# The last probability tile of each attention step is transposed through HBM blocks and VectorE instead of TensorE, with new program orders

**Trace summary.** The page is one execution under the profiler, slowest core; times in us unless marked ns, Lnnn a source line. Parts: engine busy times, 40 slices in busy tenths (PEclk is TensorE's granted clock), DMA queues, the critical chain, the costliest instruction groups (busy, mean ns, idle before and its releaser), DMA issues.

```text
span 1139.6 us, 20496 instructions
## 1 busy us (share of the span) xinstructions
PE 1103.6 (97%) x6464; PEld 964.2 (85%) x6464; DVE 912.2 (80%) x2664; ACT 758.0 (67%) x2144; POOL 739.8 (65%) x845
## 2 busy tenths in 40 slices
PE   4789999999999999999999999999999999999997
PEld 2578888888888888888888888888888888888885
DVE  8778788877878878887888788787787878878784
ACT  3376676666767667666767667676676766676663
POOL 7675666665767567576676667666676756766651
PEclk9799999999999999999999999999999999999999
DMA  6224223233233323332232422424224322322220
GB/s 230 66 56 128 59 56 112 61 107 75 56 106 95 92 61 79 87 115 55 74 103 49 128 67 46 112 69 117 56 66 112 103 74 66 92 67 66 65 66 28
DMA packets 184588, 94.65 MB, mean 83 GB/s; under 512 B 138016, under 2 KB 171424, under 8 KB 182560
## 3 DMA queue, kind: packets, MB, share of 16 engines
q1 hardware_dynamic: 175264, 59.78, 20.7%
q0 software_dynamic: 9216, 33.56, 9.7%
HBM read 74.44 MB, written 18.87 MB: 82 GB/s over the span
## 4 chain that ended last, share of the span: by engine, by line
PE 93%; DVE 2%; ACT 1%; DMA 1%; issue 1%; POOL 0%; SPq 0%; POOLq 0%; DVEq 0%; ACTq 0%
PE score_ps L405 19%; PE proj_ps L339 13%; PE proj_ps L341 13%; PE proj_ps L340 13%; PE turn_ps L419 12%; PE o_ps L339 7%; PE o_ps L341 6%; PE o_ps L340 6%; PE turn_ps L394 2%; PE score_ps L385 1%; PE turn_ps L462 0%; DMA kv_raw<-kv,rows_now 0%; PE score_ps L451 0%; DVE pt_lo L726 0%; DMA key_rows<-kv_raw 0%
## 5 line engine op out<-in xcount | busy, mean ns | idle before, releaser
L983 POOL TENSOR_SCALAR probs<-probs,row_inv 128x640 f32<-128x640 f32 x256 | 208.1, 816 | 236.6 <-DVE row_inv L748 236.4
L564 ACT ACTIVATE probs<-probs,row_bias,inv_rms 128x640 f32<-128x640 f32 x256 | 235.3, 919 | 86.0 <-DVE row_bias L743 85.5
L559 ACT ACTIVATE pt_hi<-turn_ps 128x512 fp32r<-128x512 f32 x320 | 188.5, 590 | 155.1 <-PE turn_ps L419 155.1
L726 DVE TENSOR_TENSOR pt_lo<-turn_ps,pt_hi 128x512 fp32r<-128x512 f32 x320 | 216.6, 682 | 36.3 <-ACT pt_hi L559 31.9
L736 DVE CUSTOM_DVE_ANT_0 probs<-score_ps,mask 128x640 f32<-128x640 f32 x256 | 209.0, 816 | 9.0 <-PE score_ps L405 1.2
L339 PE MATMUL proj_ps<-wqkv_hi,xt_hi 128*128 128x256 f32 (+1 forms) x512 | 179.7, 351 | 7.1 <-DVE xt_lo L840 7.1
L419 PE MATMUL turn_ps<-const,probs 128*128 128x128 f32 x1280 | 181.5, 272 | 1.4 <-POOL probs L983 1.2
L341 PE MATMUL proj_ps<-wqkv_hi,xt_lo 128*128 128x256 f32 (+1 forms) x512 | 173.9, 340 | 0.0
L340 PE MATMUL proj_ps<-wqkv_lo,xt_hi 128*128 128x256 f32 (+1 forms) x512 | 172.3, 337 | 0.0
L419 PEld LDWEIGHTS turn_ps<-const,probs 128*128 128x128 f32 x1280 | 152.9, 140 | 20.4 <-POOL probs L983 1.4
L339 PE MATMUL o_ps<-pt_hi,v_hi 128*128 128x512 f32 x320 | 132.9, 415 | 6.4 <-DVE pt_lo L726 5.2
(11 more groups left out here) (108 smaller groups left out, 2342.2 us busy)
## 6 DMA issues: line engine op xcount, KB each, us to landing
key_rows<-kv_raw SPq DMA_DIRECT2D x64, 256.0 KB, 2.6
w_raw<-w_qkv SPq DMA_DIRECT2D x7, 1536.0 KB, 6.9
lora_bt<-key_rows SPq DMA_DIRECT2D x128, 64.0 KB, 2.5
down<-key_rows SPq DMA_DIRECT2D x128, 64.0 KB, 2.5
w_raw<-w_o SPq DMA_DIRECT2D x8, 1024.0 KB, 5.3
out<-acc SPq DMA_DIRECT2D x8, 256.0 KB, 2.2
probs<-x_t SPq DMA_DIRECT2D x2, 512.0 KB, 4.9
probs<-x_t SPq DMA_DIRECT2D x1, 1024.0 KB, 10.5
```

Of the source, the lines that this page charges most:

```text
L559: nc.scalar.activation(pt_hi[:, (s.at + k) % 2, :], turn_ps[:, k % 2, :], ACT.Copy).then_inc(p_hi, 1)
L564: nc.scalar.activation(row, row, ACT.Exp, bias=row_bias[:, s.slot, h:h + 1], scale=inv_rms[:, s.slot, h:h + 1], accum_out=row_sum[:, s.slo ...
L726: nc.vector.tensor_tensor(pt_lo[:, slot, :], turn_ps[:, k % 2, :], pt_hi[:, slot, :].bitcast(F32), ALU.subtract).then_inc(p_lo, 1)
L983: nc.gpsimd.tensor_scalar(row, row, row_inv[:, s.slot, h:h + 1], 1.0, ALU.mult, ALU.mult).then_inc(p_scaled, 1)
```

**Old kernel.**

| what | before |
|---|---|
| time, median of 3 runs (range) | 1143.51 us (1141.94 to 1143.95) |
| the profiled execution: time; span | 1141.41 us; 1139.6 us |
| granted TensorE clock, mean | 0.993 of full speed |
| busy: TensorE; VectorE; ScalarE; GpSimd | 97%; 80%; 67%; 65% |
| chain that ended last: TensorE; VectorE; ScalarE; DMA | 93%; 2%; 1%; 1% |
| of the chain: transposes of probabilities (L419) | 12% of the span |
| DMA packets; under 512 B | 184,588; 138,016 |

**Computes.**

```python
x = x + (x @ B[id].T) @ A[id].T                       # per sequence
q, k, v = x @ Wq.T, x @ Wk.T, x @ Wv.T                # 32, 8, 8 heads of 128
q, k = rope(rmsnorm(q, q_norm_w)), rope(rmsnorm(k, k_norm_w))
k_all, v_all = concat(cache[pages], new)              # 512 + 128 rows
scores = q @ k_all.T * SCALE;  scores[cache rows >= length] = -1e30
o = softmax(scores) @ v_all
x = x + o.reshape(b, s, 4096) @ Wo.T
```

**Modification.** Tiles 0 to 3 are still turned by TensorE. Tile 4 (the 128 new keys) is stored from `probs` to HBM (`prob_rows`), loaded back in 32 x 32 blocks over `down`, and turned by VectorE's transpose into `probs_turned` in SBUF; ScalarE makes its upper part from there, and GpSimd, not VectorE, the lower part. The second buffer of the key blocks moves from `down` to a part of `const`. All five programs get a new order. The diff, cut to its core:

```diff
+BY_DMA = 1
+ON_PE = KT + 1 - BY_DMA
-        key_blocks = [lora_bt[:].rearrange("p c n -> p (c n)"), down[:, 0:L]]
+        key_blocks = [lora_bt[:].rearrange("p c n -> p (c n)"), const[:, C_KEY:C_KEY + L]]
+        probs_turned = key_order_at
+        prob_blocks = down[:, 0:BY_DMA * QW]
+        prob_rows = nc.dram_tensor("prob_rows", (P, REP * BY_DMA * P), F32, kind="Internal").ap()
...
# SyncE
                 elif s.at == 1:
-                    sp.wait_ge(up_done, 2 * CH)
+                    sp.wait_ge(keys_ordered, 1)
+            def store_probs(s):
+                sp.wait_ge(p_scaled, s.count(REP, REP))
+                if (s - 1).real:
+                    sp.wait_ge(probs_loaded, (s - 1).count(64, 64))
+                sp.dma_start(prob_rows.rearrange("p (h n) -> p h n", h=REP),
+                             probs[:, s.slot, :, ON_PE * P:NK]).then_inc(probs_stored, 16)
+            def load_probs(s):
+                sp.wait_ge(probs_stored, s.count(16, 16))
+                if (s - 1).real:
+                    sp.wait_ge(p_blocks_turned, (s - 1).count(BY_DMA, BY_DMA))
+                else:
+                    sp.wait_ge(up_done, 2 * CH)
+                rows = prob_rows.rearrange("(a x) (g n) -> x g a n", x=BLOCK, n=P)
+                for j in range(P // BLOCK):
+                    part = slice(j * BLOCK, (j + 1) * BLOCK)
+                    sp.dma_start(prob_blocks[part, :].rearrange("x (g a c) -> x g a c", a=P // BLOCK, c=BLOCK),
+                                 rows[:, :, :, part]).then_inc(probs_loaded, 16)
+                if i.real:
+                    store_probs(i)
+                    load_probs(i)
...
                 if fetched.real:
                     store_keys(fetched)
-                    load_keys(fetched)
...
+                if fetched.real:
+                    load_keys(fetched)
...
# TensorE
             def turn_queries(s):
-                    pe.wait_ge(p_lo, (s - 2).count(5, 4))
+                    pe.wait_ge(p_lo, (s - 2).count(ON_PE, 4))
             def weigh_values(s, k):
-                pe.wait_ge(p_lo, s.count(5, k + 1))
+                if k < ON_PE:
+                    pe.wait_ge(p_lo, s.count(ON_PE, k + 1))
+                else:
+                    pe.wait_ge(p_lo_pool, s.count(BY_DMA, k + 1 - ON_PE))
                 if after.real:
                     scores(after, 2)
+                    scores(after, 3)
                 if i.real:
                     weigh_values(i, 2)
-                if after.real:
-                    scores(after, 3)
-                if i.real:
-                    turn_probs(i, 4)
                 if before.real:
                     out_projection(before)
...
# ScalarE
             def split_probs(s, k):
-                act.wait_ge(p_turned, s.count(5, k + 1))
+                if k < ON_PE:
+                    act.wait_ge(p_turned, s.count(ON_PE, k + 1))
+                else:
+                    act.wait_ge(p_blocks_turned, s.count(BY_DMA, k + 1 - ON_PE))
                 act.wait_ge(pv_done, s.count(5, k - 1))
-                nc.scalar.activation(pt_hi[:, (s.at + k) % 2, :], turn_ps[:, k % 2, :], ACT.Copy).then_inc(p_hi, 1)
+                nc.scalar.activation(pt_hi[:, (s.at + k) % 2, :], turn_ps[:, k % 2, :] if k < ON_PE else probs_turned[:],
+                                     ACT.Copy).then_inc(p_hi, 1)
...
+                if i.real:
+                    split_probs(i, 3)
                 if in_used:
                     split_weights(i.group + 1, 3, i + 2)
-                    split_weights(i.group + 1, 4, i + 2)
+                if ahead.real:
+                    use_q(ahead)
+                if after.real:
+                    exponentials(after, 2)
+                    exponentials(after, 3)
+                if i.real:
+                    split_probs(i, 4)
...
# VectorE
+            def turn_prob_blocks(s, k):
+                if k == ON_PE:
+                    dve.wait_ge(probs_loaded, s.count(64, 64))
+                if s.at or k > ON_PE:
+                    dve.wait_ge(p_lo_pool, s.count(BY_DMA, k - ON_PE))
+                nc.vector.transpose(probs_turned[:].rearrange("p (h n) -> p h n", h=REP),
+                                    prob_blocks.rearrange("p (h t n) -> p t h n", h=REP, t=BY_DMA)[:, k - ON_PE]
+                                    ).then_inc(p_blocks_turned, 1)
...
                 if after.real:
                     invert_sum(after, 2)
                 if i.real:
-                    lo_probs(i, 4)
+                    turn_prob_blocks(i, 4)
+                    lo_probs(i, 3)
                 if after.real:
                     invert_sum(after, 3)
...
                 if ahead.real:
+                    newton(ahead, slice(0, REP), q_guessed, q_newton, q_scale_ready)
                     lo_new_key(ahead)
                     lo_queries(ahead)
...
# GpSimd
+            def lo_probs(s, k):
+                pool.wait_ge(p_hi, s.count(5, k + 1))
+                slot = (s.at + k) % 2
+                nc.gpsimd.tensor_tensor(pt_lo[:, slot, :], probs_turned[:], pt_hi[:, slot, :].bitcast(F32),
+                                        ALU.subtract).then_inc(p_lo_pool, 1)
...
+                if after.real:
+                    scale_probs(after, 0)
+                if ahead.real:
+                    sum_q(ahead)
+                if after.real:
+                    scale_probs(after, 1)
                     scale_probs(after, 2)
+                if i.real:
+                    lo_probs(i, 4)
+                if after.real:
                     scale_probs(after, 3)
                 if ahead.real:
                     lo_keys(ahead)
```

More of the change, by code:

```diff
@@ L228, in program @@
         keys_stored, keys_loaded = sem("keys_stored"), [sem("keys_loaded0"), sem("keys_loaded1")]
+        probs_stored, probs_loaded, p_blocks_turned, p_lo_pool = (
+            sem("probs_stored"), sem("probs_loaded"), sem("p_blocks_turned"), sem("p_lo_pool"))
         blocks_turned, keys_hi, keys_lo = sem("blocks_turned"), sem("keys_hi"), sem("keys_lo")
@@ L315, in body @@
                     wait_weights(sp, 0, IN_PIECES)
+                if i.real:
+                    store_probs(i)
+                    load_probs(i)
+                if i.at == -1:
                     sp.dma_start(w_raw[:, 0:REP * HID], w_o[0]).then_inc(w_loaded, 16)
+                if i.real and i.batch == 1 and i.group + 1 < HK:
+                    wait_weights(sp, i.group, PIECES)
                 if fetched.real:
                     store_keys(fetched)
-                    load_keys(fetched)
                 if i.real and i.batch == 1 and i.group + 1 < HK:
-                    wait_weights(sp, i.group, PIECES)
                     sp.dma_start(w_raw[:], w_qkv[i.group + 1]).then_inc(w_loaded, 16)
@@ L324, in body @@
                     wait_weights(sp, i.group + 1, IN_PIECES)
+                if fetched.real:
+                    load_keys(fetched)
+                if i.real and i.batch == NB - 2 and i.group + 1 < HK:
                     sp.dma_start(w_raw[:, 0:REP * HID], w_o[i.group + 1]).then_inc(w_loaded, 16)
@@ L414, in turn_probs @@
                 elif k < 2:
-                    pe.wait_ge(p_lo, (s - 1).count(5, 5 - k))
+                    pe.wait_ge(p_lo, (s - 1).count(ON_PE, 4 if k else 3))
                 else:
-                    pe.wait_ge(p_lo, s.count(5, k - 1))
+                    pe.wait_ge(p_lo, s.count(ON_PE, k - 1))
                 for h in range(REP):
@@ L490, in body @@
                     q_projection(ahead)
+                if i.real:
+                    weigh_values(i, 1)
                 if i.at == -2:
@@ L493, in body @@
                 if i.real:
-                    weigh_values(i, 1)
                     turn_probs(i, 3)
@@ L615, in body @@
                     split_weights(i.group, 7, i - 2)
-                    split_weights(i.group, 8, i - 2)
                 if i.real:
                     split_probs(i, 0)
+                if i.at == -2:
+                    split_input(1)
+                if out_used_before:
+                    split_weights(i.group, 8, i - 2)
                 if ahead.real:
@@ L625, in body @@
                 if i.at == -2:
-                    split_input(1)
                     act.wait_ge(rope_ready, 1)
@@ L630, in body @@
                     split_weights(i.group + 1, 0, i + 2)
+                if after.real:
+                    exponentials(after, 0)
+                if i.real:
+                    split_probs(i, 2)
+                if after.real:
+                    exponentials(after, 1)
+                if in_used:
                     split_weights(i.group + 1, 1, i + 2)
@@ L633, in body @@
                     split_weights(i.group, 9, i - 2)
[L634 to L638, removed]
                 if in_used:
                     split_weights(i.group + 1, 2, i + 2)
+                if i.at == -2:
+                    keep_residual((4, 6))
                 if i.real:
```

(68 more changed lines are left out.)

**After the run.** Run time went up by 1.8%.

The changed kernel takes 1163.72 us (median of 4 runs, 1160.48 to 1164.08) against 1142.72 us before: a ratio of 1.0177, 95% interval 1.0155 to 1.0198. It is slower by 21 us where about 21 us less were forecast.

What follows compares the result with a forecast made beforehand. TensorE was taken to bound the body (chain on it 93% of the span, busy 97%). 1143.5 - 27.5 for removed transposes + 7 for late last tiles = 1123; forecast 1122 us, 8 in 10 between 1113 and 1135.

Steps and rivals of the forecast that it cites:

- four transposes of 0.43 us per step: TensorE, each of 64 steps: removing four transposes was to save about 0.43 us, 27.5 us in all.
- VectorE swaps a subtraction for a transpose of the same tile: VectorE, each step: one subtraction goes, one transpose of the same tile comes; no time was charged.
- The tight place: GpSimd's added 1.31 us subtraction: last tile's lower part ready at about 535.6, wanted by TensorE at 535.82; 7 us charged.
- 3 us were set aside: Ordinary steps: 3 us counted because the 0.2 us slack before TensorE needs the last tile's lower part will not always hold.
- The 4 us for the seven steps: Seven steps where ScalarE splits projection weights ahead of the exponentials: 4 us counted for the last tile's lower part coming late.
- The transfers through HBM are hidden: Last tile's store and four loads per step: some 8 us, while the tile is turned almost a step later.
- The strongest way to a slower kernel: Exponentials, ScalarE's upper part, GpSimd's lower part 0.75 us late every step, or short packets late: 1164 us; slower had 0.08.
- the full 27.5 us: TensorE: whole saving forecast from removing four transposes per step, about 0.43 us in each of 64 steps.

**Why the prediction was wrong.**

The forecast was 1122 us (1113 to 1135); the kernel took 1163.72 us, 21 us more than before instead of about 21 us less.

**TensorE bounds the kernel, and four transposes of 0.43 us per step leave it.** This held: with one operand of a few small VectorE instructions put in PSUM (the cause named below), the changed kernel's ordinary step took 16.29 us against 16.72 before, 0.43 less, and that kernel took 1129.84 us, 0.9899 of the kernel before. In the changed kernel itself only 0.09 us per ordinary step were left of it.

**"VectorE swaps a subtraction for a transpose of the same tile", with nothing charged for the new order on VectorE.** This is the step that failed. The main cause of the measured time is one moved line on VectorE: the Newton step for the queries' norm (four small instructions that refine ScalarE's guess of 1 / root mean square) now runs at the end of the step, where GpSimd is busy, and its instructions with two SBUF operands wait for GpSimd's: 1236 and 665 ns on 4 columns, where they took 164 ns before. The queries' lower part is late by it, and TensorE waits twice, about 0.17 us each, in every ordinary step; the second step of each group takes 18.4 us with this wait and 16.4 without. With one operand of these instructions in PSUM and the order kept, the time fell by 33.9 us to 1129.84 us, inside the forecast's range; with that one line moved back and nothing else it fell by 21.3 us, to 1142.42 us. Of the other edits, cutting GpSimd's subtraction for the last tile to 16 of 512 columns gave 2.9 us, and two moves of weight pieces cost time. What the prediction should have done for VectorE is what it did for GpSimd: look at which instructions of the two now stand side by side.

**The tight place is the last tile's lower part on GpSimd, 0.2 us of slack, 7 us in all.** The slack in ordinary steps was right (ready at 547.05, used at 547.27), and they show no wait there, where 3 us were set aside. The 4 us for the seven steps in which ScalarE splits projection weights were about right: from the turning of the queries to the matmul behind the last tile's values there are 2.41 us in these steps, 1.83 in an ordinary one, so 4.1 us in all; ahead of the turning they take another 0.22 us each (16.85 against 16.63). The timeline of one of them:

```profile
579.57 1.63 POOL L1021 TENSOR_TENSOR pt_lo<-key_order,pt_hi 128x512 fp32r<-128x512 f32 x1 [0.41 <-ACT pt_hi L600]
...
580.54 0.40 PE L377 MATMUL o_ps<-pt_hi,v_lo 128*128 128x512 f32 x1
...
581.26 0.50 PE L375 MATMUL o_ps<-pt_hi,v_hi 128*128 128x512 f32 x1 [0.32 <-POOL pt_lo L1021]
```

GpSimd's subtraction ends at 581.20 here, and TensorE starts 0.72 us behind its last matmul instead of 0.23. In the second step of each group the same stretch takes 2.11 us, 2.0 us in all, and 1.83 with the operand in PSUM. So this place was priced well in sum, though not for the ordinary steps, and it was not the costly one.

**The transfers through HBM are hidden.** In the steps, yes: 2.6 us for the store and 2.6 us for a load, and VectorE's transpose waits for them once in the whole trace, at the end. At the end the forecast charged nothing. There the tile's way is in TensorE's way: from the last scaling to the values of tile 4 it takes 10.96 us (1142.68 to 1153.64), against 10.99 before (1120.11 to 1131.10), so the transposes saved there are not gained. The timeline at the end of the changed kernel:

```profile
1140.60 1.30 POOL L1021 TENSOR_TENSOR pt_lo<-key_order,pt_hi 128x512 fp32r<-128x512 f32 x1 [0.49 <-ACT pt_hi L600]
...
1141.88 0.80 POOL L1043 TENSOR_SCALAR probs<-probs,row_inv 128x640 f32<-128x640 f32 x1
...
1150.84 0.71 DVE L779 STREAM_TRANSPOSE key_order<-down 128x512 f32<-128x512 f32 x1 [3.10 <-DMA down<-prob_rows]
...
1153.64 0.50 PE L375 MATMUL o_ps<-pt_hi,v_hi 128*128 128x512 f32 x1 [0.49 <-POOL pt_lo L1021]
```

The end is 2.6 us longer, nearly all of it ahead of that scaling. The rows show a part: GpSimd now makes the lower part (1.30 us) before it scales the last row. The late Newton step is another: with its operand in PSUM the end is 1.4 us longer than before.

**The start was not looked at.** The first turning of queries comes 3.5 us later. The trace shows a cause, which no run tested: a weight piece on VectorE (128x512), 0.72 us in the kernel before, takes 8.52 us, while GpSimd runs seven instructions on two tensors without a break (25.44 to 34.05). The timeline of the changed kernel:

```profile
25.44 3.76 POOL L267 TENSOR_TENSOR wqkv_lo<-w_raw,wqkv_hi 128x512 fp32r<-128x512 f32 x3
26.09 8.52 DVE L267 TENSOR_TENSOR wqkv_lo<-w_raw,wqkv_hi 128x512 fp32r<-128x512 f32 x1
...
32.80 1.25 POOL L1082 TENSOR_TENSOR rope<-acc,norms 128x512 f32<-128x512 f32 x1
```

**The strongest way to a slower kernel gave 1164 us.** The time met the measured one by luck, as the mechanism was another: not the last tile's chain late by 0.75 us in every step, because GpSimd slows beside VectorE, but VectorE held up beside GpSimd, in a chain of its own.

**What stays open.** The late place is not harmful by itself: moved alone in the kernel before, it cost 4 us and nothing in ordinary steps. Nor is GpSimd's added subtraction what makes it harmful: cut to 16 of 512 columns, the changed kernel still took 1160.83 us, since the Newton step then met GpSimd's next instructions. So it is taken to be the new orders of both engines together; which of GpSimd's moves weighs most was not separated. Of the 15 us by which 1129.84 us misses the full 27.5 us, the trace puts 3.7 us at the start, 1.4 us at the end, and most of the rest in the seventh step of each group (17.9 us against 17.1 before, with the transposes gone). Two waits of TensorE stand in it: the 0.58 us for the last tile of the step before, told above, and 0.9 us for tile 0, whose lower part comes behind a weight piece that takes VectorE 1.51 us beside GpSimd's. Moving that piece behind two maskings made the kernel 3.1 us slower, as it met GpSimd there again, so its share isn't settled.

**What to carry to other kernels.**

When a program's order is changed, check for each moved VectorE instruction what GpSimd does at that moment: an instruction on 4 columns with its operands in SBUF can last as long as GpSimd's 1.3 us beside it. Such instructions belong where GpSimd idles, or get one operand from PSUM, which took the wait away without a change of order. And a wait hidden on a helper engine is to be followed to the buffer that it delays: here 0.66 and 1.23 us on VectorE became 0.34 us per step on TensorE, which was nearly all that the change had won.

**What the runs showed of the hardware.**

A waiting VectorE instruction does not always get in between two instructions of GpSimd that follow each other closely: in the changed kernel's start the one on 512 columns took 8.52 us, until just after the last of seven (34.05), while a small one on 4 columns ended where the first one beside it ended (531.21). A VectorE instruction with a single SBUF tensor waits as well (`half_var`, 4 columns: 1.21 us beside GpSimd with the short lower part, 0.16 us on average in the kernel before), but one with an operand in PSUM doesn't: the accumulation beside GpSimd took 0.69 us on average before and after (59 each). Cutting GpSimd's subtraction for the last tile from 1.30 to 0.22 us did not free VectorE either; it brought GpSimd's next instruction to the same place.
